# A fourteen-stage transformer stack on one core: one transfer split in two, q kept once, new step orders

### Which function is being tuned?

```python
def shift_token(t):
    t1, t2 = jnp.split(t, 2, axis=-1)
    t2 = jnp.pad(t2, ((0, 0), (1, 0), (0, 0)))[:, :-1]
    return jnp.concatenate([t1, t2], axis=-1)

def _layer(x, ...):
    qkv = shift_token(x) @ wqkv
    ...                                   # l2norm, rotary, local attention
    x = x + o @ wo
    h = shift_token(x)                    # the shift in l3_layer_post
    h = (h - mu) / jnp.sqrt(var + 1e-05) * lg + lb
    h = h @ w1 + b1
    a, g = jnp.split(h, 2, axis=-1)
    return x + (a * gelu(g)) @ w2 + b2
```

### What does the change do?

Four things change.

- The shift in `l3_layer_post` is sent as two transfers, of 112 and of 15 partitions, in place of one of 127.
- A second view of the hand-over buffer, `QK`, holds for each pair q and k side by side, each once. `half_rows` gives a head's 64 partitions of both. Layer 1's, 2's and 3's attention use it; their transposed pair is taken out of PSUM with one copy of 128x1024, and q after the maximum with one of 128x512. Layer 1's feed-forward (`CAUSAL`) keeps `QX` and `KX`.
- The clear of `QX` is in layer 1's feed-forward, and no longer in layer 2's and 3's attention.
- All step orders (`ORDERS`) are new; `SLOT_ORDERS`, which maps slots to them, is as before.

```diff
+def half_rows(a, h):
+    rows = slice(64 * (h % 2), 64 * (h % 2) + 64)
+    return a.QK[rows, h // 2, 0:L], a.QK[rows, h // 2, L:2 * L]
...
-def turn_stacks(nc, m, lane, a, stkk, ready, cleared=None):
+def turn_stacks(nc, m, lane, a, stkk, ready, cleared=None, once=False):
...
         eng.wait_ge(lane.filled, f + pair + 1)
+        if once:
+            copy(a.QK[:, pair, :], lane.atb).then_inc(lane.taken, 1)
+            return
         copy_q(copy, a, pair, lane.atb[:, 0:L])
         copy(a.KX[:, pair, :], lane.atb[:, L:2 * L]).then_inc(lane.taken, 1)
...
-            q, k = score_rows(a, h)
+            q, k = (score_rows if kind == CAUSAL else half_rows)(a, h)
...
-            copy_q(nc.scalar.copy, a, 2 * g + n, m.psb[:, RING[at % NR], 0:L]).then_inc(ring_out, 1)
+            if kind == CAUSAL:
+                copy_q(nc.scalar.copy, a, 2 * g + n, m.psb[:, RING[at % NR], 0:L]).then_inc(ring_out, 1)
+            else:
+                nc.scalar.copy(a.QK[:, 2 * g + n, 0:L], m.psb[:, RING[at % NR], 0:L]).then_inc(ring_out, 1)
...
 def l1_ffn_pre(nc, m, lane, a, b, l):
+    cleared = clear_q(nc, m, lane, a)
...
-    turn_stacks(nc, m, lane, a, s.stkk, stacked)
+    turn_stacks(nc, m, lane, a, s.stkk, stacked, cleared)
...
 def rope_attn_pre(nc, m, lane, a, b, weight, row, interleaved):
-    cleared = clear_q(nc, m, lane, a)
...
-    turn_stacks(nc, m, lane, a, s.stkk, stacked, cleared)
+    turn_stacks(nc, m, lane, a, s.stkk, stacked, once=True)
...
-        sp.dma_start(s.h[1:P, :, half:D], y[0:P - 1, :, half:D]).then_inc(moved, 16)
+        sp.dma_start(s.h[1:113, :, half:D], y[0:112, :, half:D]).then_inc(moved, 16)
+        sp.dma_start(s.h[113:P, :, half:D], y[112:P - 1, :, half:D]).then_inc(moved, 16)
         sp.dma_start(s.h[0:1, 1:NT, half:D], y[P - 1:P, 0:NT - 1, half:D]).then_inc(moved, 16)
...
-        dve.wait_ge(moved, 32)
+        dve.wait_ge(moved, 48)
...
 ORDERS = [
-    {"tensor": "a3c1a1b1a1b1a1b1a1b1a1b1c1b1c1b2a1b3c1b3a2b1c1b1c1b1a1c1a1c1a3c2a4c1a1",
-     "vector": "b4a1b5c1a1c1b1a1c1a1b2a1b1c2a1c1a1c1a1c3b1",
+    {"tensor": "a4b1a1b1a1b1a1b1a1b1c2b2a1b1a1c1b1c1b1a1b1a1c1b1a1c1b1c1a4b1a1c1b1a1c1b1c1a1b1a1c1",
+     "vector": "b4a1b5c1a2b1a1c1b1a1c1a1b1a1c1a1c1b1c2b1c3",
...
+            a.QK = whole[:, 0:4096].bitcast(BF16).rearrange("p (c n) -> p c n", c=8)
```

More of the change, by code:

```diff
@@ L1444, in l1_attn_pre @@
     stacked = stack_parts(nc, m, lane, s.raw_heads, a.stkq, s.stkk, s.res, (normed, 1))
-    turned = turn_stacks(nc, m, lane, a, s.stkk, stacked)
+    turned = turn_stacks(nc, m, lane, a, s.stkk, stacked, once=True)
     turn_tok(nc, m, lane, s.raw[:, :, 0:D], a.hT, turned)
@@ L1477, in tensor @@
                 for n, j in enumerate(order):
-                    h = 4 * g + j
+                    q, k = half_rows(a, 4 * g + j)
                     ins = nc.tensor.matmul(m.ps[:, 2 * (i % 2) + n // 2, (n % 2) * P:(n % 2 + 1) * P],
-                                           a.KX[:, h // 2, t * P:(t + 1) * P], a.QX[:, q_slot(h), t * P:(t + 1) * P],
-                                           start=True, stop=True)
+                                           k[:, t * P:(t + 1) * P], q[:, t * P:(t + 1) * P], start=True, stop=True)
                 ins.then_inc(scores, 1)
@@ L2160 @@
 ORDERS = [
-    {"tensor": "a3c1a1b1a1b1a1b1a1b1a1b1c1b1c1b2a1b3c1b3a2b1c1b1c1b1a1c1a1c1a3c2a4c1a1",
-     "vector": "b4a1b5c1a1c1b1a1c1a1b2a1b1c2a1c1a1c1a1c3b1",
[L2163 to L2167, removed]
+    {"tensor": "a4b1a1b1a1b1a1b1a1b1c2b2a1b1a1c1b1c1b1a1b1a1c1b1a1c1b1c1a4b1a1c1b1a1c1b1c1a1b1a1c1",
+     "vector": "b4a1b5c1a2b1a1c1b1a1c1a1b1a1c1a1c1b1c2b1c3",
+     "scalar": "b4a1b1c1b3c1b1a1b7a1",
+     "sync": "b1a1b5"},
@@ L2168 @@
+    {"tensor": "a1c1a1c1b2c1b1c1b1a1b1a2b2a1c1b1a3b1c1b1a2c1b1a1c1b1a3b1a2b1a1b1c1b1a2b1c1a2c1a2",
+     "vector": "b4c3a6b5a5b1a1c1a2b1c2a1b1a4b1a2c1a1b1a2c3",
+     "scalar": "c2b4a1b4a1b1a2b1a2b1a3b1a2b1a2b1a1b1a2b1a4",
      "sync": "a4b6"},
-    {"tensor": "a2c1b2a1c1b3c1a3b1c1b1c1b1a2b1c1b1a2b1a2b2a3b4a9",
-     "vector": "b4a1c1a3c1a5b5a1c2b1a3b1c1a2b1a1b1a2b1a6",
-     "scalar": "b6a1b1a2b2a1b1c1a2b1a3b3a2b2a9",
+    {"tensor": "a1c1b1c1b1a1b1c1b2a2b1a1c1b1a2b1a1c1b1c1b1a3b1a1b1a2b1a2b1a1b1a1b1a1b1a5",
+     "vector": "b3c1b1c1a4c1a2b5a4b1c1a2b1c1a3b1a4b2a5",
+     "scalar": "b5a1b1a1b3a2b1c1a2b1a3b1a2b1a1b1a2b1a2b1a4",
@@ L2172 @@
      "sync": "a4b6"},
[L2173 to L2187, removed]
-     "gpsimd": "b1a1b1a1b1a1b3a1"},
@@ L2189 @@
[L2189 to L2249, removed]
@@ L2250 @@
-    {"tensor": "a2c1a5b1a1b1a3c1a2b1a2c1a5c1a7c1b1a1b1c1b1",
-     "vector": "b1a2b1a1b1a2b1a3c1b1a2b6c1a2b4a4c3",
-     "scalar": "b2a17b1c1b1a1b1",
-     "gpsimd": "b1a3b1a1"},
[L2254 to L2257, removed]
-    {"tensor": "b1a1b1a2b1a1b1a1b1a1b1a1b1a1b1a1b1a1b1a1b1a1b1a1b1a1b1a1b1a1b1a2b1a2b1a1b1a1b2",
-     "vector": "b5a1c1a1b3a1b2a1b2a1b1a1b2a1b2a2b3a2b1a1",
-     "scalar": "b1a1b1a1b2a1b2a1b2a1b2a1b2a1b2a1b1a1b2a2b4",
+    {"tensor": "a1b1a1b1c1b1a1b1c1b2c1b1a1c1a1b1a1b1a2b1a3b1c1a3b1a2b1a2b1c1a2b1a1b1a1b1a2b2",
+     "vector": "b4a2c1a4c1a3c1a3c1a5b1a2b1a1b1a4b5c1b1",
+     "scalar": "b6a3b2a1b1a2b1a2b1a2c1a10"},
@@ new lines @@
+    {"tensor": "c2b1c1b4a8b4a1c1b1a1b1c1a2b1a1b2c1b1a1b1a4b1a3b2",
+     "vector": "b3c1b1c1a3c1a2c1a1b1a1b2a1b5c1b1",
+     "scalar": "b5a1b4a1b2c1a1"},
+    {"tensor": "a1c1a2c1a3c1a2b1c2b4a1b1c1b2a1b1c2b2a2c2b2a1b1c1b1a1b1a4b1a3b2",
+     "vector": "b4c3a3c1a2c2a1c2b2a1b1c1b2a1b3c1b1",
+     "scalar": "c2a1b11a2"},
+    {"tensor": "a1c1a2c1a1b1a2b1a1b1a1b1c1b1c1b1c1a1b1a2b1a1c1b1a5b1a4c1b1c1b1c2b1c1b1",
+     "vector": "b10c2a1c1a3b5a1c1a1b1a1c1a1c1b1c2b1c2b1",
+     "scalar": "c2b3a1b6a1b2a1b2"},
@@ new lines @@
+    {"tensor": "c1a4c1a16b1a3b1a2b1a5b1c1a1b1a2b1a4c1a7c1a5b1a3b1a1c1b1a10b1a3b1c1a2c1a1c1b1a6b1a1c1a4c1a4b1a4",
+     "vector": "b1a2b1a1b1a14b1a3b6a7c1a2c2a4b1a2b1a2b1a4b1a3b1a5c1a1b1a11c1a1b1a2c3b1c2b1",
+     "scalar": "c2b1a1b1a5b1a1b1a1b1a3b1a9b1a2b1a1b1a4b1a11b1a6b1a13b1a9",
+     "gpsimd": "b2a2b5a2"},
+    {"tensor": ("a1c1a9c1a8b1a2c1a3c1b1c1a2b1c1a2b1a4b1a2b1a4c1a3c1a7c1a2b1c1a2b1a2c1a1b1a2c1b1a2c1a4b1a3c1a2b1a2c1b1"
+         "a4c1a4b1a11"),
+     "vector": ("b1a2b1a2c1a2b1a3b1a2b1a5c1a2b1a2b2c1b2c1a4c1a2c1a1c1a1c1a2c1a1c1a1c1a1b1a1b1a2b1a1b1a2b1c1a2c1a2c1a1"
+         "c2a1c1a1c2a3c1a2b1a2c1a2c1a2b1a2c1a5c1b1c5b1c4"),
+     "scalar": "b1a1b1a1c1a1b1a3b1a3b1a1b1a5c1a3c1a5b1a1b1a1b1a2b1a5b1a9b1a7b1a18",
+     "gpsimd": "b3a1b1c1a1b3a2c1"},
@@ new lines @@
+    {"tensor": ("a2c1a2c1a3b1c1a2b1a2c1a2b1a2c1a1b1a4c1a3b1a10c1a1c1a3c1a8c1a2c1a2c1a2c1a3c1a10b1a2b1c1a2b1a1c1b1a3b1"
+         "a2b1a3b1a2b1a5b1a4"),
+     "vector": ("b1a1b1a1c1a1b1a1c1a1b1a4c1a4c1a7c1a1c3a4c1a2c1a2c1a3b2a1c1a2c2a1c1a1c1a2c1a1c1a2c1a2c1a2c1a2c1a2b1a1"
+         "c1a1b1a1b1a4b1a2b1a2b1a2c1a1b1c1b1c2b1c3b1c3"),
+     "scalar": "b3c1b1a1b1a6b1a3c1a3c1a20b1a5b1a2b1a2b1a4b1a4b1a4b1a11b1a1",
+     "gpsimd": "b2a1c1a1b1a1b4a1c1b1"},
+    {"tensor": "c1a1c1a1c2b1c1b1c1b1a1b1a1b1a1c1a1c1a3c1a2c1a1c1a1c1a1c2b2c1b1a1b1c1b1a1b2a1b1a1b1",
+     "vector": "b1c1b1c1b1c1b1c1a2c4a2c3a1b1a1c1a3c3a1c4a1c1a1c1a1b1c1b4c1b2c1a1b1c1a1b1c2b1c2a2c1b1c3",
+     "scalar": "b1c1b5c2a1b2a1b1a1b4a1b1",
+     "gpsimd": "a1b1c1b6c1b1"},
@@ new lines @@
+    {"tensor": "c1a1c1b1a1b1c1b1a1b1c1b1a15b9",
+     "vector": "b4a3c1a2b1a12b11",
+     "scalar": "b6a4b8",
+     "gpsimd": "a1b8"},
+    {"tensor": "a1c3a2b1c1b1a1b1a1b1a1b1a1b1a2b1a2b1a1b1a2b1a1b1a2b1a1b2",
+     "vector": "b2a1b1a1b7a1c1a5b5a3b1a3b1a3b2",
+     "scalar": "b8a1b3a1b1a2b1",
+     "gpsimd": "a1b7"},
+    {"tensor": "a2c1a14c1a4c1a3c1b1a12b1a2b1a4b1a5b1a3b1a16b1a3b1a1b1a4b1a3b1a2b1a3b1a3b1a4",
+     "vector": "b1a18b1a2b1a2b3c1a3b1a3b1a1b1a3b1a17b1a2b1a2b1a6b1a2b1a3b4",
+     "scalar": "a1b1a13b1a2b1a5b1a3b1a3b1a6b1a5b1a3b1a2b1a5b1a5b1a6b1a7",
+     "gpsimd": "b1a1b2a2b4a1"},
@@ new lines @@
+    {"tensor": "c1a6c1a2c1a8c1a4c1a3c1b1a9b1a1c1a1c1a3c1a12c1a4c1a2c1a2b1a3c1a5c1a4c1a5c1a1b1a9b1a3b1a1",
+     "vector": ("b1a2c1a2b1a2c1a3c1a2b1a6c1a4b1a1c2a3c1a2c1a2c1a1c2a1b1a1b1a1b1c1a2c1a1c1a1c1a1c1a3c1a1c1a2c1a5c1a3b1"
+         "c1a2b3a2c1b1a1b1a1b2a1c1a5c10"),
+     "scalar": "c1a1b1a8c1b1a5c1a45b1a3b1a3b1a1",
+     "gpsimd": "b1a1c1a2b1a1c1"},
+    {"tensor": "c5a1c1b1a3b1a1c1a1c1a1c1b1c1a2c1a1c1a2c1a2c1a1c1a2c1a3b1a2b2",
+     "vector": "c1b1c2b1c1b2a1c4a1c3b1a1b4c1b1c1b1c6a1b1c1a1c1b2c1a1b1c1a1c1a1c1a1c3a1c1a1c1a1c3",
+     "scalar": "c1a1b1a2b1c2a8b3",
+     "gpsimd": "b1c1b1c1",
+     "sync": "a8b1a5"},
@@ new lines @@
+    {"tensor": "b1a4b1a11b1a7b3",
+     "vector": "b4c1a4b1a1b5a2b1a1b3a1b1a3",
+     "scalar": "a2b1a3b1a6b3",
+     "gpsimd": "c1b2",
+     "sync": "a12b1d1a1"},
+    {"tensor": "b1a3b1a6b1a12b1a1b2",
+     "vector": "b4c1a2b3a1b2a1b2a1b2a1b1a1b1a5",
+     "scalar": "b1a2b1a9b3",
+     "gpsimd": "c1b2",
+     "sync": "a8b1a5"},
+    {"tensor": "b2a1b1a2b1a1b1a11b1a1b1a1b1a1b1a1b1a1b1a2b2",
+     "vector": "b4a1c1a2b3a1b2a1b2a1b2a1b2a1b1a1b1a2b1a1b1",
+     "scalar": "b2a1b1a1b1a1b1a3b1a1b2a1b1a1b1a1b1a1b1",
```

(53 more changed lines are left out.)

55 lines of the change are left out of this document (28 added, 27 removed).

### What did one profiled run look like?

The page is one execution under the profiler, slowest core; times in us unless marked ns, Lnnn a source line. Parts: engine busy times, 40 slices in busy tenths (PEclk is TensorE's granted clock), DMA queues, the critical chain, the costliest instruction groups (busy, mean ns, idle before and its releaser), DMA issues. The chain is left out here.

```text
span 3509.0 us, 64853 instructions
## 1 busy us (share of the span) xinstructions
PE 2800.5 (80%) x24849; PEld 1787.8 (51%) x24849; DVE 2270.1 (65%) x5496; ACT 1778.4 (51%) x4408; POOL 906.9 (26%) x875
## 2 busy tenths in 40 slices
...
DMA packets 136365, 159.41 MB, mean 45 GB/s; under 512 B 84469, under 2 KB 111349, under 8 KB 134522
## 3 DMA queue, kind: packets, MB, share of 16 engines
...
## 5 line engine op out<-in xcount | busy, mean ns | idle before, releaser
L1051 DVE TENSOR_REDUCE nm<-ps 128x1 f32<-128x512 f32 (+4 forms) x832 | 442.6, 563 | 103.4 <-PE ps L972 59.6
L1094 ACT ACTIVATE core<-ps 128x512 f32<-128x512 f32 (+3 forms) x832 | 376.7, 510 | 125.9 <-PE ps L1003 86.4
L274 POOL TENSOR_TENSOR rstd<-ve,weights 128x4 f32<-128x4 f32 x80 | 81.0, 1013 | 1170.0 <-DVE ve L251 1169.5
L427 ACT COPY hand<-ps 64x512 bf16<-64x512 bf16 x448 | 259.8, 580 | 172.1 <-PE ps L459 132.4
L969 PE MATMUL ps<-hand 128*128 128x128 bf16 (+3 forms) x1024 | 296.7, 328 | 60.1 <-DVE nm L1051 33.2
L1000 PE MATMUL ps<-hand 128*128 128x512 bf16 (+3 forms) x1024 | 271.2, 307 | 19.4 <-ACT hand L427 10.1
L1922 POOL TENSOR_TENSOR pre<-pre,sin 128x512 f32<-128x512 f32 x128 | 221.8, 1753 | 244.2 <-ACT pre L1891 227.8
L2038 ACT ACTIVATE core<-ps,nm 128x128 f32<-128x128 f32 x512 | 181.9, 374 | 127.7 <-DVE nm L2053 127.2
L1691 PE MATMUL ps<-hand 128*128 128x128 f32 x1408 | 202.2, 304 | 42.6 <-DMA hand<-in_experts 42.5
L1927 POOL TENSOR_TENSOR ss<-ss,weights 128x16 f32<-128x16 f32 x64 | 195.4, 3054 | 118.0 <-DVE ss L1942 116.4
L1850 PE MATMUL ps<-weights,pre 128*128 128x512 f32 x384 | 209.2, 643 | 18.9 <-ACT pre L1894 18.8
...
## 6 DMA issues: line engine op xcount, KB each, us to landing
...
core<-shear SPq DMA_DIRECT2D x256, 32.0 KB, 1.9
...
```

The costliest lines, as they stand in the source:

```text
L427: ins = copy(a.QX[64 * e:64 * e + 64, q_slot(2 * pair + e), :], src[64 * e:64 * e + 64, :])
L1051: nc.vector.tensor_reduce(nm_of(h, qts), src, AX.X, ALU.max, negate=True).then_inc(negmax, 1)
L1094: nc.scalar.activation(prob8[:, i % PROBS, 0:L - q0], m.ps[:, RING[at % NR], 0:L - q0], ACT.Exp).then_inc(ring_out, 1)
```

### What were the times without the change?

| | |
|---|---|
| median of 3 runs | 3526.99 us (3520.63 to 3535.27) |
| profiled execution | 3510.88 us, its span 3509.0 us |
| PE (matmul) busy | 2800.5 us, 80% |
| DVE (VectorE) busy | 2270.1 us, 65% |
| ACT (ScalarE) busy | 1778.4 us, 51% |
| POOL (GpSimd) busy | 906.9 us, 26% |
| mean granted TensorE clock | 0.868 of full speed |
| DVE idle until the shift's DMA (post<-y) landed, next instruction L242 | 38.7 us in 8 waits, longest 9.0 |
| the same, next instruction L1936 | 29.3 us in 4 waits |
| ACT half-partition copies, L427 64x512 bf16 | 448, mean 580 ns, 259.8 us |
| DVE half-partition copies, L427 64x512 bf16 | 192, mean 421 ns, 80.9 us |

### What did the forecast say?

TensorE was taken as the nearest thing to a bound, busy 371 of 420 us in layer 3's feed-forward. Shift 40 us, q once 15 and orders 5 sum to 60 us, giving 3467 us, between 3415 and 3520.

### Faster or slower?

The kernel now needs 3.8% less time.

| | before | changed |
|---|---|---|
| median | 3523.81 us (3519.54 to 3535.27, 4 runs) | 3392.78 us (3387.21 to 3394.78, 4 runs) |
| profiled execution, span | 3509.0 us | 3392.2 us |
| ratio to before | | 0.9621, 95% interval 0.9594 to 0.9648 |
| waits of VectorE that the shift's landing ended | 94.1 us in 16 | 5.1 us in 2, and 3.7 us in 4 |
| ScalarE's table loads | 92 | 78 |

A forecast was written before the change was run, and what follows sets the result against it.

The forecast's parts named there:

- q kept once: Attention of layers 1 to 3: fewer q copies were to save 1.5 us a slot, about 15 us.
- the shift transfer: Layer 3's feed-forward: split in 112 and 15 partitions, landing in about 3 us, it was to give 40 us.
- The step that failed: TensorE, busy 8.47 of 9 us, hides most of the shift's wait: 2.5 of 6 us come back in 16 slots.
- The last slot: With no other work to hide the shift's wait, it was to give nearly all of the 6 us.
- The step orders: New orders touching every slot were given 5 us.
- The rival that the prediction named: Model-made orders put steps behind late-ending waits: 1.5 us in each of 54 slots, ending at 3550 us; slower had chance 0.06.
- scores over 64 rows: Attention of layers 1 to 3: they should take the same time as scores over 128 rows.
- ScalarE's share of the saving: Fewer attention copies save ScalarE about 7.6 us a slot in layers 2 and 3, 3 us in layer 1.
- The clear of q: The 3.5 us clear moves to GpSimd in layer 1's feed-forward, ahead of its use: no gain or cost.

### Why was the prediction wrong?

The prediction was 3467 us, between 3415 and 3520, and the kernel takes 3393. The direction was right and the sum, 60 us, was less than half of the 131 us measured. Added one after the other, the shift alone gave 72 us (40 forecast), the new orders on top of it 40 (5 forecast), and q kept once on top of both 12 to 23 (15 forecast).

**The main cause is the shift transfer, and its term was too small.** The transfer of 127 partitions crept out at the pace of one DMA engine; sent as 112 and 15 partitions it hardly holds VectorE. With that alone the kernel took 3444.2 us against 3516.6, 72 us less, where the prediction took 40. The mechanism was read rightly: a DMA share of 0.07 is one engine of 16, and the pace was 16 to 18 GB/s. With 113 and 14 partitions the kernel gained only 10 us. The Trainium skill, page "DMA: Bandwidth & Descriptors", section on why a DMA increments its semaphore by 16, says that a transfer issued this way runs on the largest number of engines up to 16 that divides its outer dimension. By that rule 127 and 113 run on one engine, 112 on 16 and 15 on 15. The traces agree on the first three: both slow transfers went mostly at 12 to 19 GB/s, and the 112 partitions at up to 189 GB/s with the 16 engines over 90% busy. The number of engines for the 15 cannot be read from them.

The step that failed is how much comes back. The prediction saw TensorE busy for 8.47 of 9 us during a wait and took it that most of the wait was hidden, so that only 2.5 of 6 us a slot come back. Over the kernel VectorE's waits for the shift summed to 94.1 us, and with the transfer split to 11.1 us. The 20 slots (the stretches between two barriers) from the first that has this shift became 67 us shorter, four fifths of it, or 4.2 us for each of the 16 transfers. In a slot looked at closely the split transfer released VectorE 3.9 us after the half copy's start, where the whole one took 9.3 and 3 was forecast. The last slot, which was to give nearly all, gave 3.9 us of a wait shortened by 5.5, no more than the rest. A busy TensorE in that moment did not hide the wait: in the slot looked at closely it used up the work that was ready, and was then busy for only 16.4 of the next 19.5 us, at a clock of 0.82, until VectorE had caught up. VectorE takes the norm's, the rotary's and the softmax's steps in one fixed order, so a wait before one holds them all.

**The step orders were given 5 us without a row behind it, and their interaction with the shift was left out.** This missed by 35 us, as much as the shift's term by 32. Alone they gave 15 us: 41 us less in layer 0's slots, and 37 us more in the slots with the shift. On top of the quick shift they cost only 7 us there (1209.4 us against 1202.7 for slots 37 to 56), so the two together gave 112 us by the medians, where the parts alone sum to 87. Most of what the orders gave beside the shift lies in layer 0, which nothing else in the change touches: 589.7 us with the shift alone, 544.0 with both. Layers 1 and 2 gave 10 us more. In layer 0 the wait of VectorE for the sheared scores fell from 38.7 to 14.7 us, TensorE's clock in slots 4 to 7 rose from 0.66 to 0.74, and the table loads of slot 7 fell from 14 to 4. Which of these three made the gain was not taken apart. The rival that the prediction named (orders that cost 1.5 us a slot) was real in layer 3 while the shift was slow, but smaller than the gains elsewhere.

**q kept once was given 15 us, with scores over 64 rows taken as free. They are not.** With nothing changed but the rows of the scores, the kernel became 59 us slower: 36 us in layer 2's attention, where the clock fell from 0.94 to 0.79, and 23 us in layer 3's (0.93 to 0.85). One score matmul did take the same time, 216 ns against 219 at the full clock. What costs is the change: where a score over 64 rows follows a matmul over 128 rows it starts 322 ns after it and not 216, and on the way back it is 148 ns and not 56, some 25 us in layer 2's attention by estimate. The changed kernel shows the same times. The lower clock is the other part. With q once and the old orders it was 14 us slower than before, so the fewer copies, with the moved clear, saved some 45 us (1.0035 / 1.0164 = 0.987), three times the forecast. That the net gain in the changed kernel, 12 to 23 us, lies about the forecast 15 is luck: a cost left out and a saving put too low nearly cancel. The working also took 1.5 us in each of twelve slots as 15 us, where it is 18. ScalarE's share of the saving was sized well: 27.6 us less in the four slots of layer 2's attention, where 7.6 us a slot was forecast, and 1.02 us for a wide copy, where 1.0 was. What was missed is that these copies stand in the way of TensorE: beside the kernel with the 64-row scores alone, TensorE's idle time in layer 2's attention fell from 29.4 to 16.5 us.

**The clear of q** was taken to cost nothing. With q once and the old orders layer 1's last four feed-forward slots took 322.8 us against 314.0; in the changed kernel they took 315.3. GpSimd's clear lies at the head of the slot there, but a run with the clear alone was not made, so its part in the 9 us stays open.
